# Turning the normalized input of an attention layer by transposing DMA, with a third context bank

**Profile.** The page is one execution under the profiler, slowest core; times in us unless marked ns, Lnnn a source line. Parts: engine busy times, 40 slices in busy tenths (PEclk is TensorE's granted clock), DMA queues, the critical chain, the costliest instruction groups (busy, mean ns, idle before and its releaser), DMA issues.

```text
span 1225.4 us, 25037 instructions
## 1 busy us (share of the span) xinstructions
PE 1068.5 (87%) x7152; PEld 637.1 (52%) x7153; DVE 776.0 (63%) x2083; ACT 655.2 (53%) x1127; POOL 621.2 (51%) x602
## 2 busy tenths in 40 slices
PE   4998989999988999899898704999999899999994
PEld 2544544545445445455453303666666566666662
DVE  4566666756747747767657784443333588888885
ACT  5765755747647558466475332222222366665664
POOL 5145268176375475672772873333333255445554
PEclk9999999999999999999999856999999999999997
DMA  5279264265273272550644986999999999999991
GB/s 155 70 220 319 78 153 121 90 174 147 61 191 97 79 186 82 132 146 12 168 100 137 272 256 143 214 202 204 202 207 200 211 212 238 245 242 226 244 237 60
DMA packets 304233, 206.26 MB, mean 168 GB/s; under 512 B 248592, under 2 KB 252688, under 8 KB 304016
## 3 DMA queue, kind: packets, MB, share of 16 engines
q1 hardware_dynamic: 281744, 133.52, 50.0%
q0 software_dynamic: 22400, 71.62, 17.1%
HBM read 64.61 MB, written 86.48 MB: 123 GB/s over the span
## 4 chain that ended last, share of the span: by engine, by line
PE 31%; DVE 24%; issue 17%; POOL 16%; ACT 4%; SPq 4%; DMA 2%; ACTq 1%; DVEq 0%; POOLq 0%
POOL slot_lists L505 8%; PE s_ps L1213 7%; PE h_ps L1324 7%; PE c_ps L1233 7%; PE y_ps L1340 7%; DVE u L1124 4%; DVE yl L1116 4%; DVE yo L1154 3%; POOL x L530 2%; ACT junk L744 2%; POOL y_lo L517 2%; POOL rstd_c L498 2%; SPq L418 1%; POOL rstd_z L498 1%; DVE st_c L786 1%
## 5 line engine op out<-in xcount | busy, mean ns | idle before, releaser
L1324 PE MATMUL h_ps<-sT,w_hi 128*128 128x256 f16 x1216 | 205.7, 275 | 30.0 <-DMA sT<-slot_lists 26.6
L1233 PE MATMUL c_ps<-y_hi,p_hi 128*128 128x512 f16 x512 | 200.0, 391 | 35.6 <-ACT ctxn L599 35.6
L1233 PE MATMUL c_ps<-y_lo,p_hi 128*128 128x512 f16 x512 | 199.8, 390 | 0.0
L1233 PE MATMUL c_ps<-y_hi,p_lo 128*128 128x512 f16 x512 | 199.2, 389 | 0.0
L1324 PE MATMUL h_ps<-sT,w_lo 128*128 128x256 f16 x608 | 166.8, 274 | 0.0
L505 POOL DMA_INDIRECT slot_lists<-z,slot x128 | 142.6, 1114 | 43.7 <-issue 33.3
L729 ACT ACTIVATE h<-h_ps,b_col 128x256 f32<-128x256 f32 x152 | 63.4, 469 | 162.8 <-PE h_ps L1324 162.8
L551 POOL DMA_INDIRECT lower_sum<-yo,zin x76 | 74.8, 984 | 140.4 <-DVE yo L1110 128.9
L1324 PEld LDWEIGHTS h_ps<-sT,w_hi 128*128 x1216 | 117.6, 99 | 53.9 <-issue 32.9
L599 ACT ACTIVATE ctxn<-c_ps,off_c,rstd_c 128x512 f32<-128x512 f32 x64 | 49.8, 777 | 168.4 <-DVE off_c L795 168.4
L560 POOL DMA_INDIRECT out<-yo,yl x76 | 89.7, 1180 | 96.8 <-DVE yo L1154 82.9
(11 more groups left out here) (171 smaller groups left out, 2147.6 us busy)
## 6 DMA issues: line engine op xcount, KB each, us to landing
yl<-lower_sum SPq DMA_DIRECT2D x38, 520.0 KB, 4.4
xres<-in_L_attn_x SPq DMA_DIRECT2D x64, 256.0 KB, 2.7
y<-in_L_attn_x SPq DMA_DIRECT2D x7, 2048.0 KB, 8.1
stage<-in_L_ffn_w SPq DMA_DIRECT2D x16, 512.0 KB, 5.2
slot_lists<-pad SPq DMA_DIRECT2D x15, 520.0 KB, 5.3
lower_sum<-pad SPq DMA_DIRECT2D x8, 520.0 KB, 6.3
sT<-slot_lists SPq DMA_TRANSPOSE x152
y<-in_L_attn_x SPq DMA_DIRECT2D x4, 512.0 KB, 5.0
```

The costliest lines, as they stand in the source:

```text
L1233: last = pe.matmul(c_ps[t % 2][:, :], l[:, j, rows], r[:, j, :], start=(j == 0 and i == 0), stop=(j == T - 1 and i == 2))
L1324: last = pe.matmul(into, l, sT[:, c % 6, :, kk, :], start=(k == 0 and i == 0), stop=(k == KD - 1 and i == 2))
```

**Starting point.**

| | before |
|---|---|
| time, median of three (lowest to highest) | 1226.98 us (1226.68 to 1227.72) |
| the profiled execution's own time; its span | 1227.22 us; 1225.4 us |
| busy over the span | PE 1068.5, DVE 776.0, ACT 655.2, POOL 621.2 us |
| 245 to 340 us (attention): PE, DVE, ACT, POOL busy | 87.58 (531 matmuls and transposes), 64.95, 57.64, 58.10 us of 95 |
| 245 to 340 us: mean granted clock of TensorE; busy share of the DMA engines | 0.96; 0.50 |
| 800 to 1225 us (experts): PE busy; granted clock; DMA | 393.96 us of 425; 0.98; 0.92 |

**Computes.**

```python
B, S, D, E, CAP = 8, 1024, 512, 8, 256          # 8192 tokens; 8 experts, 2 per token
y = layernorm(x)
scores = einsum('bid,bjd->bij', y, y)
attn = softmax(scores, axis=1)
x = x + layernorm(einsum('bij,bjd->bid', attn, y))
z = layernorm(x)                                 # then the experts
gates = softmax(z @ gate_w); topk_g, topk_i = top_k(gates, 2)
h = gelu(z @ w1[e] + b1[e]); o = h @ w2[e] + b2[e]
out = sum over the token's two experts of o * topk_g.sum()
x = x + layernorm(out)
```

**Patch.** The two halves of y lie side by side in one tile `y16`, and VectorE makes the low half that GpSimd made. ScalarE rounds y of the next batch ahead of the first two context tiles, and SyncE's transposing DMA turns it into `yT` beside the first four. TensorE's transposes of y, their bank and the copies out of it are gone; the bank is the third context bank. The logits of a tile are taken one context tile later. GpSimd sends at most one tile's rows to the lists in a step, the last three tiles of a batch one batch later (not so in the last batch). The pads of the lists are written over two batches.

```diff
...
             y = sb("y", [P, 2, T, D], F32, a)
-            yT_hi = sb("yT_hi", [P, KD, S], F16, a)
-            yT_lo = sb("yT_lo", [P, KD, S], F16, a)
+            yT = sb("yT", [P, 2 * KD, S], F16, a)
...
             p32 = sb("p32", [P, 3, S], F32, a)
-            y_hi = sb("y_hi", [P, 2, T, D], F16, a)
-            y_lo = sb("y_lo", [P, T, D], F16, a)
...
+            y16 = sb("y16", [P, 2, T, 2 * D], F16, a)
...
             s_ps = [bank(f"s_ps{i}", a, (P, S)) for i in range(2)]
-            c_ps = [bank(f"c_ps{i}", a) for i in range(2)]
-            t_ps = bank("t_ps", a)
+            c_ps = [bank(f"c_ps{i}", a) for i in range(3)]
...
-            yt_ps = [t_ps[:, :], s_ps[1][:, HALF:S]]
...
         y_done = sem("y_done")
-        yT_done, yT_hi_done, yT_lo_done = sem("yT_done"), sem("yT_hi_done"), sem("yT_lo_done")
+        yT_in = sem("yT_in")
...
-        Y_AHEAD = {2: (0, 1), 3: (2,), 4: (3,), 5: (4,), 6: (5,), 7: (6, 7)}
...
+        Y_HIGH = {1: (0, 1, 2, 3), 2: (4, 5, 6, 7)}
+        Y_LOW = {1: (0, 1), 2: (2, 3), 3: (4, 5), 4: (6, 7)}
...
-            sp.wait_ge(consts, NCONST)
...
+            def turn_y(q, par, t):
+                sp.wait_ge(ylo_done, T * q + t + 1)
+                sp.nop(nofuse=True)
+                if t == 0 and not is_first(q):
+                    sp.wait_ge(s_done, T * q)
+                    sp.nop(nofuse=True)
+                sp.dma_start_transpose(yT[:, :, t * P:(t + 1) * P], y16[:, par, t, :]).then_inc(yT_in, 16)
...
-                    sp.wait_ge(yT_done, T * (b + 1))
...
                         turn_z(b, par, t - 2)
+                    if not last:
+                        for u in Y_LOW.get(t, ()):
+                            turn_y(b + 1, 1 - par, u)
...
                                      ).then_inc(xres_in[t % 2], 16)
-                    if is_first(b):
-                        for at in pads_at[2 * t:2 * t + 2]:
+                    if isinstance(b, int) and b < 2:
+                        for at in pads_at[T * b + t:T * b + t + 1]:
                             write_pads(at)
+            for t in range(T):
+                turn_y(0, 0, t)
+            sp.wait_ge(consts, NCONST)
...
-            SEND = {2: (0,), 3: (1, 2), 4: (3,), 5: (4, 5), 6: (6, 7)}
...
+            SEND = {2: (0,), 3: (1,), 4: (2,), 5: (3,), 6: (4,)}
+            SEND_LAST = {2: (0,), 3: (1, 2), 4: (3,), 5: (4, 5), 6: (6, 7)}
...
             def batch(b, h, par):
-                for j in range(T):
-                    if not is_first(b):
-                        pool.wait_ge(pv_done, T * b)
-                    pool.wait_ge(yhi_done, T * b + j + 1)
-                    pool.tensor_tensor(y_lo[:, j, :], y[:, par, j, :], y_hi[:, par, j, :], ALU.subtract).then_inc(ylo_done, 1)
...
                     power(rstd_x[:, :], var_x[:, :], ln1_var, b + 2, ln1_rstd)
+                if not isinstance(b, int) or b >= 2:
+                    for u in range(5, T):
+                        scatter(b - 2, par, u)
...
                     if not is_first(b):
-                        for u in SEND.get(t, ()):
+                        for u in (SEND_LAST if is_last(b) else SEND).get(t, ()):
...
                 act.wait_ge(y_done, T * q + t + 1)
-                act.activation(y_hi[:, par, t, :], y[:, par, t, :], ACT.Copy).then_inc(yhi_done, 1)
...
-            def yT_high(q, t):
-                act.wait_ge(yT_done, T * q + t + 1)
-                act.activation(yT_hi[:, :, t * P:(t + 1) * P], yt_ps[t % 2].rearrange("p (k c) -> p k c", k=KD),
-                               ACT.Copy).then_inc(yT_hi_done, 1)
+                if t == 0 and (not isinstance(q, int) or q >= 2):
+                    act.wait_ge(pv_done, T * (q - 1))
+                act.activation(y16[:, par, t, 0:D], y[:, par, t, :], ACT.Copy).then_inc(yhi_done, 1)
...
                 act.wait_ge(c_off, T * b + t + 1)
-                act.activation(ctxn[:, t % 2, :], c_ps[t % 2][:, :], ACT.Identity, bias=off_c[:, t:t + 1],
+                act.activation(ctxn[:, t % 2, :], c_ps[t % 3][:, :], ACT.Identity, bias=off_c[:, t:t + 1],
...
                         z_high(b - 1, before_h, 1 - par, T - 1)
-                    if not is_first(b) and j == 5:
+                    if not is_first(b) and j == 6:
...
                 for t in range(1, T + 1):
-                    if not is_last(b):
-                        for u in Y_AHEAD.get(t, ()):
-                            yT_high(b + 1, u)
...
                         copy_logits(b, 0, CUT)
+                    if not is_last(b):
+                        for u in Y_HIGH.get(t, ()):
+                            y_high(b + 1, 1 - par, u)
...
                     if not is_last(b):
-                        if t - 1 + AHEAD < T:
-                            norm_x(b + 1, 1 - par, t - 1 + AHEAD)
-                        y_high(b + 1, 1 - par, t - 1)
+                        if t == 1:
+                            for u in range(AHEAD, T):
+                                norm_x(b + 1, 1 - par, u)
...
             act.activation(gate_hl[:, :, 0, :], gate[:, :, :], ACT.Copy, scale=WSCALE).then_inc(gate_hi_done, 1)
-            for t in range(3):
-                norm_x(0, 0, t)
+            norm_x(0, 0, 0)
             for t in range(T):
-                yT_high(0, t)
-                if t + 3 < T:
-                    norm_x(0, 0, t + 3)
-            for t in range(T):
+                if t + 1 < T:
+                    norm_x(0, 0, t + 1)
...
-            def yT_low(q, t):
-                dve.wait_ge(yT_hi_done, T * q + t + 1)
-                cols = slice(t * P, (t + 1) * P)
-                dve.tensor_tensor(yT_lo[:, :, cols], yt_ps[t % 2].rearrange("p (k c) -> p k c", k=KD),
-                                  yT_hi[:, :, cols], ALU.subtract).then_inc(yT_lo_done, 1)
+            def y_low(q, par, t):
+                dve.wait_ge(yhi_done, T * q + t + 1)
+                dve.tensor_tensor(y16[:, par, t, D:2 * D], y[:, par, t, :], y16[:, par, t, 0:D], ALU.subtract).then_inc(ylo_done, 1)
...
-                stats(c_ps[t % 2][:, :], st_c, mv_c, var_c, off_c, rstd_c, EPS * PSCALE * PSCALE,
+                stats(c_ps[t % 3][:, :], st_c, mv_c, var_c, off_c, rstd_c, EPS * PSCALE * PSCALE,
...
                     if not is_last(b):
-                        for u in Y_AHEAD.get(t, ()):
-                            yT_low(b + 1, u)
+                        for u in Y_LOW.get(t, ()):
+                            y_low(b + 1, 1 - par, u)
...
             for t in range(T):
-                yT_low(0, t)
+                y_low(0, 0, t)
...
         def _(pe):
-            def transpose_y(q, par, t):
-                n = T * q + t
-                pe.wait_ge(y_done, n + 1)
-                if t % 2 and not is_first(q):
-                    pe.wait_ge(exp_done, T * q)
-                if not isinstance(n, int) or n >= 2:
-                    pe.wait_ge(yT_lo_done, n - 1)
-                for k in range(KD):
-                    last = pe.transpose(yt_ps[t % 2][:, k * P:(k + 1) * P], y[:, par, t, k * P:(k + 1) * P], ident[:, :])
-                last.then_inc(yT_done, 1)
...
                 if j == 0:
-                    pe.wait_ge(yT_lo_done, T * (b + 1))
+                    pe.wait_ge(yT_in, 16 * T * (b + 1))
...
                     for k in range(KD):
-                        for i, (l, r) in enumerate(((yT_hi, yT_hi), (yT_hi, yT_lo), (yT_lo, yT_hi))):
-                            last = pe.matmul(row[:, lo:hi], l[:, k, mine], r[:, k, lo:hi],
+                        for i, (l, r) in enumerate(((k, k), (k, KD + k), (KD + k, k))):
+                            last = pe.matmul(row[:, lo:hi], yT[:, l, mine], yT[:, r, lo:hi],
...
                 m = T * b + t
-                if 0 in js and (not isinstance(m, int) or m >= 2):
-                    pe.wait_ge(ctxn_done, m - 1)
+                if 0 in js and (t >= 3 or not is_first(b)):
...
+                    pe.wait_ge(ctxn_done, m - 2 if t >= 3 else T * b + (t - 1, t - 1, -2)[t])
...
                         pe.wait_ge(plo_done, T * b + j + 1)
-                        pe.wait_ge(ylo_done, T * b + j + 1)
-                    for i, (l, r) in enumerate(((p_hi, y_hi[:, par]), (p_hi, y_lo), (p_lo, y_hi[:, par]))):
-                        last = pe.matmul(c_ps[t % 2][:, :], l[:, j, rows], r[:, j, :],
+                    for i, (l, r) in enumerate(((p_hi, 0), (p_hi, D), (p_lo, 0))):
+                        last = pe.matmul(c_ps[t % 3][:, :], l[:, j, rows], y16[:, par, j, r:r + D],
...
                     late = not is_first(b)
-                    scores(b, j, (lambda: logits(b - 1, T - 5 + j)) if late and j < 5 else (lambda: None),
+                    scores(b, j, (lambda: logits(b - 1, T - 6 + j)) if late and j < 6 else (lambda: None),
...
                 for t in range(2, T):
-                    if not is_last(b):
-                        for u in Y_AHEAD[t]:
-                            transpose_y(b + 1, 1 - par, u)
```

(7 more changed lines are left out.)

**Forecast.** TensorE was taken to set the pace between 25 us and about 640 us. Gains of 71 us at best, less 5 us for the later start and 8 us for rounding and shared DMA, gave 58 us: 1169 us, range 1135 to 1212 us.

**After the run.** Run time went down by 4.1%.

| | before | after |
|---|---|---|
| time, median of four (lowest to highest) | 1226.83 us (1225.74 to 1227.72) | 1176.70 us (1174.57 to 1179.69) |
| ratio, 95% interval | | 0.9594 (0.9571 to 0.9616) |
| the profiled execution's own time; its span | 1227.22; 1225.4 us | 1179.69; 1177.9 us |
| busy: PE, DVE, ACT, POOL | 1068.5, 776.0, 655.2, 621.2 us | 1022.0, 758.4, 620.9, 542.4 us |
| first scores; last tile of scores of the last batch begins; first expert matmul | 25.4; 643.6; 752.3 us | 28.8; 591.8; 700.2 us |

The kernel is 50.1 us faster, and all of it comes between the first scores and the last: that stretch is 55.2 us shorter (618.2 against 563.0), and the start is 3.5 us later. From the last scores to the first expert matmul both take 108 us. The profiled execution of the kernel after, the slowest of its four, then spends 4.6 us more on the experts than that of the kernel before.

What follows compares the result with a forecast made beforehand.

Steps and rivals of the forecast that it cites:

- TensorE sets the pace: Between 25 us and about 640 us, TensorE was said to bound the kernel, a batch taking about 85 us.
- the statistics arrive more evenly: GpSimd, losing its subtraction and no longer sending two tiles in one step, would give this; no size of its own.
- The transposes are 25 us: Taking the transposes of y off TensorE, eight groups of four a batch, would gain 25 us over seven batches.
- 28 us of bank waits go: Of TensorE's 35.6 us of waits for normalized context to free a bank, a third bank would remove 28 us.
- The waits for the low half of y: TensorE's waits for this half, 7.4 us over all batches, would go, gaining 6 us.
- The clock's term of 12 us: With fewer TensorE waits, perhaps half the loss to the lower granted clock, 3.4 us a batch, would come back: 12 us.
- The late start: Before the first scores, at 25.36 us, turns now go through DMA, so the start slips by about 5 us.
- The strongest way to a slower kernel: Y turns queue behind other DMA, delaying each batch's scores 10 us in seven batches; near 1240 us; slower 0.10.

**Why the prediction was right in its sum and wrong in its cause.**

The prediction said 1169 us, in 1135 to 1212 us; the kernel took 1176.7 us, from 1226.8 us. The main cause of the gain is one that the prediction mentioned without a price: GpSimd sends fewer rows to the experts' lists during the context tiles. With only the sending changed, the kernel before took 1190.8 us, 35.8 us less. With everything changed except the sending, it took 1224.4 us, about 2 us less; there the sending is worth 47.7 us, so the parts are not independent. In one order they add up so: sending 35.8 us gained; turning y by DMA, moving the rounding and the smaller changes that go with it, still with two context banks, 8.1 us lost (1198.9 us); the third bank 22.2 us gained (1176.7 us).

- "TensorE sets the pace" is the step that failed: beside the context tiles with rows to send, GpSimd set it. TensorE's 24 matmuls of a tile take 5.2 us. GpSimd's step for the tile, two powers, an addition and the indirect transfers, takes 5.7 to 6.0 us with one tile sent and 8.2 to 8.6 us with two. A late power makes a late offset, a late normalization and a bank that comes free late. The profile said so: its chain of work that ended last put GpSimd's issuing of rows (`POOL slot_lists`, 8% of the span) first of all lines, and the 2.41 us wait of TensorE at 259.39 us ended a chain of four such transfers. I read the wait's last link, ScalarE's normalization, and not what stood before it.
- The sending was read as smoothing ("the statistics arrive more evenly"). Its size could have been worked out from rows: in six batches three tiles leave the context stage; a tile is two transfers, and a transfer takes 1.27 us from start to start. That is 7.6 us a batch. With the rows sent as before but all else changed, a batch takes 84.8 us instead of 77.1, 7.7 us more. So the number of tiles in the stage accounts for the size; that they go one at a time was not tried by itself.
- "The transposes are 25 us" mis-sized what TensorE's transposes of y are worth. Put back as dead work between the context tiles of the changed kernel, they cost 9.0 us. Of their 24.6 us, 9 us ran in time in which TensorE would otherwise wait, and some 6.6 us came back because TensorE's other work ran at a mean granted clock of 0.99 instead of 0.97.
- "28 us of bank waits go" was near in size: the waits went from 35.6 to 4.8 us, and with two banks put back the changed kernel takes 22.2 us more. But with the rows sent as before, the third bank and all the rest together gained about 2 us. That the bank pays because TensorE can run ahead of GpSimd's uneven steps, and only once these are short, is argued: no run gave the kernel before a third bank alone.
- The waits for the low half of y did go (7.4 us to none). The clock's term of 12 us came to nothing in the kernel after: 0.97 granted from 60 to 640 us before, 0.97 from 60 to 590 us after, where new waits of about 3 us, on the chosen experts, had taken the place of the old ones. The term was not idle: with only the sending changed, the clock averaged 0.99 from 60 to 590 us and TensorE's same work took 16.7 us less. With the new waits gone, in the changed kernel with the ranks counted a tile later, it was 0.99 as well, but nothing was gained by it, for other waits came instead.
- Those new waits, 18.2 us, were not foreseen. They are no loss of their own: with the ranks counted a tile later they vanish, and the kernel takes 1175.8 us, the same, with 18.4 us of waits for the context bank in their place between the first scores and the last. Only with two more tiles a batch sent beside the scores as well did it take 1163.3 us, so GpSimd's steps were what came next behind them.
- The late start was right: the first scores begin 3.5 us later (5 forecast). The strongest way to a slower kernel, that scores wait for the last turned y, came in one batch alone, with 5.7 us.

That the sum came out near, 58 us forecast and 50.1 us measured, is luck: terms set too high (the transposes at 25 us, where 9.0 us were measured, and the clock at 12 us, where nothing came) stood in for the sending, which had no price.

The Trainium skill, Perfetto Trace Analysis, "Identifying the Most-Contended Engine", tells the reader to optimize the engine of the highest occupancy first; TensorE it judges by its share of peak arithmetic and by its weight loads, and not by the time its matmuls are busy. Over the span that would have passed GpSimd by: at 51% it was the least busy of the four before the change. The Trainium skill, Perfetto Trace Analysis, "Optimization Strategy", adds that the most-contended engine can change between regimes, and with this the trace agrees for the three engines judged by occupancy: from 248 to 282 us GpSimd led them, busy 26.7 of 34 us, before VectorE with 16.4 and ScalarE with 16.1. TensorE's matmuls were still busier, 31.1 us (its weight loads 15.3), and GpSimd's gaps of 0.3 us between transfers do not count as busy.

**What to carry to other kernels.**

When a wait's releaser is a cheap instruction, follow the chain back until an engine is met that waits for nothing: here a power of 0.6 us stood behind 5 us of transfer issues in the same engine's order. Price an in-order engine by its step, the distance between two of the same instructions a tile apart, issue gaps included, and compare it with the bottleneck's time for the tile. Work that nobody waits for, such as sending results away, belongs in the stage in which its engine has time to spare.

**What the runs showed of the hardware.**

VectorE's subtraction for the low half of the weights, two operands of 1,024 columns from SBUF, was slower while GpSimd subtracted y beside it. Before, with that subtraction on GpSimd, and after, without (ns: least, median, most):

```profile
L858 DVE SCALAR_TENSOR_TENSOR p_lo<-p,pinv,p_hi x64: 1276/1285/2178, 41.3 to 649.4; 128x1024 f16<-128x1024 f32 x64
```

```profile
L860 DVE SCALAR_TENSOR_TENSOR p_lo<-p,pinv,p_hi x64: 1264/1283/1285, 44.1 to 597.5; 128x1024 f16<-128x1024 f32 x64
```

In one batch before, GpSimd's subtraction ran from 285.80 to 297.17 us, and three of VectorE's in it took 2.17, 1.84 and 1.99 us. In the kernel before with only the sending changed, which keeps GpSimd's subtraction, the longest is 2178 ns again. The Trainium skill, SBUF — State Buffer, "Who interferes with whom", says that a VectorE instruction with two SBUF inputs contends with a GpSimd instruction that reads SBUF; the trace agrees.
